# Graph message layer on one core: the atom stream goes through PSUM in eight parts a quad instead of four halves in SBUF

## The chip, the cores and the metric

The kernel runs on 1 core of one Trainium2 chip. The number that counts is the device time of one execution in microseconds. The kernel before took 1524.5 us, the median of 3 runs (1523.18 to 1525.46).

## The reference

`x` has 100,000 rows of 256 f32 values (the atoms), and there are 25,000 edges with a source, a destination, 64 attributes and a weight. With `ssp(v) = softplus(v) - log 2`:

```
h   = relu(layernorm(x))
Wij = (ssp(edge_attr @ Wf1 + bf1) @ Wf2 + bf2) * edge_weight
m   = segment_sum((h @ W_in2f)[dst] * Wij, src, 100000)
out = x + h + ssp(m @ Wo1 + bo1) @ Wo2 + bo2
```

## The kernel before

**Two passes.** The main loop runs over 49 quads. A quad is 512 edges (4 tiles of 128) and, beside them, 2048 rows of `x`: two groups of 1024, each loaded as 8 rows of 256 values a partition. In one turn the loop handles the edges of the quad (gather their rows of `x`, normalise, project, filter, multiply, sum rows of equal source, add them to `segment_sums` in DRAM) and streams the quad's 2048 rows: out = x + relu(layernorm(x)) + `lone_row`, where `lone_row` is what the last layer gives an atom without edges. After the loop a second pass (from line 677, 707 and 970 on) reads the 49 quads of sums, runs the output layer, and adds to the rows of `out` that have edges. The change touches only the main loop and a few lines of its set-up.

**How a quad is streamed.** SP loads a group into `xs` (a ring of XS = 4 groups, L264) and stores it from `hs` (a ring of HS = 2, L309). VectorE takes statistics of all 16 row blocks (`stream_stats`, L745) a quad ahead, and ScalarE writes relu(scale * x + bias) of 128x256 blocks from `xs` into `hs` (`norm_stream`, L441), in four halves of four blocks. For halves 0, 1 and 2 TensorE copies x into the PSUM tile `ps_u` (`copy_x`, L590: f32 matmuls with the identity) and adds `lone_row` there with two bf16 matmuls of 32 rows each (L593; three bf16 parts of the row sum to it). VectorE then adds `hs` and `ps_u` (`combine`, L920, 128x1024). Half 3 has no help from TensorE: VectorE adds `xs` (L923) and then `lone_row` (L926).

**What sets the order.** Every engine runs its instructions in the order written and waits on semaphores. The order of one turn is written out by hand: ScalarE from L465, TensorE from L659, VectorE from L929. TensorE handles the projection (L602), the filter (L622) and the merge (L654 to L656) of the quad before within the turn of this one. `stream_stats` of the next quad, four small steps for rstd and shift (`norm_1` to `norm_4`, VectorE) and `seed` (ScalarE) carry the statistics to the next turn.

**The queues.** SP waits for a group's combined halves, stores the group and then loads the group that comes 4 later into the freed place (L306 to L311). POOL issues, per quad, four gathers (L359) for the quad 4 later, four look-ups of a slot in a table (L367), and four adds into `segment_sums` (L377) in two pairs. A pair waits until ScalarE has written the merged rows (`rows_ready`, L460) and until all adds before it have landed (`added`). `xg` holds gathered rows of XG = 4 quads, `row_now` merged rows of RN = 4.

Of the kernel before, what the change touches and what calls it, by code (L numbers as in the profile page):

```python
# [6 lines left out]
P = 128  # L7
ATOMS, EDGES, F, R = 100000, 25000, 256, 64
KC = F // P
JT = 4  # L10
# [20 lines left out]
XS, HS, XG, RN, EN = 4, 2, 4, 4, 2  # L31
ONE_HOTS = 4
# [4 lines left out]
TENSOR_HALVES = (0, 1, 2)  # L37
# [4 lines left out]
def build(nc, x, src_cols, dst_cols, attr_t, weight_cols, w_in, wf1, bf1, wf2, bf2, wo1, bo1, wo2, bo2, out):  # L42
# [3 lines left out]
    with ctx:  # L46
# [159 lines left out]
        x_copied = sem("x_copied")  # L206
        x_added = sem("x_added")
        half_summed = sem("half_summed")
# [39 lines left out]

        def on_tensor(q, b):
            return b in TENSOR_HALVES  # L250

        def copies_before(q, b):
            return q * len(TENSOR_HALVES) + sum(1 for h in TENSOR_HALVES if h < b)

        def adds_before(q, b):
            return q * 4 + b - copies_before(q, b)

        @block.sync
        def _(sp):
# [66 lines left out]
        def _(pool):  # L326
# [54 lines left out]
            for q in range(XG):  # L381
                gather(q)
# [27 lines left out]
        def _(act):  # L410
# [13 lines left out]
            def norm_edges(q):  # L424
                act.wait_ge(norm_ready, q + 1)
# [8 lines left out]
            def norm_stream(q, half):  # L434
                h, a0 = half // 2, (half % 2) * 4
                g = 2 * q + h
                if half % 2 == 0 and g >= HS:
                    act.wait_ge(out_stored[g % HS], 16 * (g // HS))
                for a in range(a0, a0 + 4):
                    c = h * GA + a  # L440
                    ins = act.activation(hs[:, g % HS, a], xs[:, g % XS, a], ACT.Relu,  # L441
                                         bias=shift[:, q % 2, c:c + 1], scale=rstd[:, q % 2, c:c + 1])
                ins.then_inc(stream_normed, 1)
# [19 lines left out]
            act.wait_ge(weights_in[2], 16)  # L463
            seed(0)
            for q in range(QUADS):  # L465
                if q >= 2:
                    keep_rows(q - 2)
                norm_edges(q)
                norm_stream(q, 0)
                if q:  # L470
                    copy_proj(q - 1)
                norm_stream(q, 1)

# [6 lines left out]
                norm_stream(q, 2)  # L480
# [3 lines left out]
                norm_stream(q, 3)  # L484

                act.wait_ge(transposed, q + 1)
# [47 lines left out]
        def _(pe):  # L534
# [47 lines left out]
            def copy_x(q, b):  # L582
                h, a0 = b // 2, (b % 2) * 4
                g = 2 * q + h
                pe.wait_ge(x_loaded[g % XS], 16 * (g // XS + 1))
                last = [4 * n + i for n in (q - 1, q) for i in TENSOR_HALVES if 0 <= 4 * n + i < 4 * q + b]
                if last:
                    pe.wait_ge(half_summed, last[-1] + 1)
                for k in range(2):
                    pe.matmul(ps_u[:, k], ident[:, :], xs[:, g % XS, a0 + 2 * k:a0 + 2 * k + 2]  # L590
                              .rearrange("p a f -> p (a f)"), start=True, stop=False)
                for k in range(2):
                    ins = pe.matmul(ps_u[:, k], all_ones[bass.ts(k, BAND), :], flat(lone_parts[bass.ts(k, BAND), :, :]),  # L593
                                    start=False, stop=True)
                ins.then_inc(x_copied, 1)
# [51 lines left out]
            def merge(q):  # L647
                pe.wait_ge(covered, q + 1)
                pe.wait_ge(msg_ready, q + 1)
                e, m = equal[:, q % EN], msg[:, q % 2]  # L650
                rows = ps_f[:, :, :].rearrange("p k (a f) -> p (k a) f", f=F)
                for w in range(2):
                    o, j = w * PAIR_W, 2 * w
                    pe.matmul(rows[:, j], e[:, o:o + P], m[:, j], start=True, stop=False)  # L654
                    pe.matmul(rows[:, j], e[:, o + P:o + 2 * P], m[:, j + 1], start=False, stop=True)
                    pe.matmul(rows[:, j + 1], e[:, o + 2 * P:o + 3 * P], m[:, j + 1], start=True, stop=True  # L656
                              ).then_inc(merged, 1)

            for q in range(QUADS):  # L659
                if q:  # L660
                    project(q - 1)
                copy_x(q, 0)
                if q:
                    turn_row(q - 1)
                    filter_2(q - 1)
                filter_1(q)
                copy_x(q, 1)
                turn_edges(q)
                if q:
                    merge(q - 1)  # L670
# [392 lines left out]
```

## Time and profile before

| | |
|---|---|
| median of the runs | 1524.5 us (1523.18 to 1525.46) |
| the profiled execution | 1523.66 us, span 1521.9 us |
| TensorE matmul (PE) busy | 1423.4 us, 94% |
| VectorE (DVE) busy | 1188.3 us, 78% |
| POOL busy | 1050.9 us, 69% |
| ScalarE (ACT) busy | 950.3 us, 62% |
| main loop, L483 of the first quad to L483 of the last | 128.4 to 1074.6 us |
| HBM | read 163.21 MB, written 183.53 MB |

The chain of waits is put down 41% to PE, 18% to POOL, 15% to DVE and 9% to ACT. The shares of busy time are means over two passes with different limits, so the prediction reads a stretch in the middle of the main loop, 400 to 1000 us.

### The profile page before, as it was taken

The numbers are of one execution on the slowest core, as the hardware profiler recorded it, in microseconds if no ns is written. First come the engines' busy times: TensorE is split into PE (matmuls) and PEld (weight loads), VectorE is DVE, ScalarE is ACT, GpSimd is POOL, SyncE is SP. The second block draws the span as 40 slices with busy tenths as digits, with TensorE's granted clock in tenths as the row PEclk, the third lists the DMA queues.
The fourth block names the chain that finished last, engine by engine and source line by source line (L and its number), as shares of the span: only waits on it lengthen the run. The fifth ranks groups of instructions, "written<-read, shape, count | busy, mean of one in ns | idle before, by whom it ended". The sixth has DMA issues, their size and how long they took to land.

```text
span 1521.9 us, 20192 instructions
## 1 busy us (share of the span) xinstructions
PE 1423.4 (94%) x6107; PEld 914.1 (60%) x6107; DVE 1188.3 (78%) x3281; ACT 950.3 (62%) x1865; POOL 1050.9 (69%) x804
## 2 busy tenths in 40 slices
PE   7788999999999999999999999999679999999994
PEld 2225666666666666666666666666447766666663
DVE  8998999999999999999999999998325554454452
ACT  0005888888888878888888888888424444443331
POOL 5002677777777777777777777776528878888886
PEclk9989999999999999999999999999879999999997
DMA  9994899989998989899899998997547877777775
GB/s 312 341 308 148 267 272 278 281 275 276 270 277 271 271 276 277 271 276 278 271 275 278 281 276 269 279 272 227 108 117 137 137 131 140 140 139 139 140 110 58
DMA packets 143788, 348.09 MB, mean 229 GB/s; under 512 B 20960, under 2 KB 105920, under 8 KB 118592
## 3 DMA queue, kind: packets, MB, share of 16 engines
q1 hardware_dynamic: 71552, 268.78, 52.8%
q0 software_dynamic: 72128, 78.02, 30.7%
q8 instruction: 49, 0.80, 0.2%
q14 instruction: 59, 0.48, 0.1%
HBM read 163.21 MB, written 183.53 MB: 228 GB/s over the span
## 4 chain that ended last, share of the span: by engine, by line
PE 41%; POOL 18%; DVE 15%; issue 11%; ACT 9%; DMA 5%; SPq 0%; DVEq 0%; POOLq 0%; ACTq 0%
POOL out_rows L404 17%; PE ps_u L590 11%; PE ps_h L602 11%; PE ps_f L622 10%; ACT hs L441 6%; DVE hs L920 4%; DMA xs<-in_x 4%; PE ps_a L634 3%; DVE high_hot L799 3%; ACT h_t L490 3%; DVE low_hot L798 2%; PE ps_u L593 2%; DVE soft L944 2%; PE ps_a L610 2%; DVE stats L745 1%
## 5 line engine op out<-in xcount | busy, mean ns | idle before, releaser
L377 POOL DMA_INDIRECT segment_sums<-row_now,add_idx x196 | 318.7, 1626 | 154.8 <-DMA segment_sums<-row_now,add_idx 75.5
L441 ACT ACTIVATE hs<-xs,shift,rstd 128x256 f32<-128x256 f32 x784 | 404.5, 590 | 0.0
L404 POOL DMA_INDIRECT out_rows<-xg,out_idx x196 | 315.6, 1610 | 92.1 <-issue 64.2
L367 POOL DMA_INDIRECT look_now<-slot_table,look_idx x196 | 216.1, 1102 | 155.4 <-DMA slot_table<-slots_i 96.0
L590 PE MATMUL ps_u<-xs,ident 128*128 128x512 f32 x588 | 281.5, 601 | 2.2 <-DVE hs L920 2.2
L745 DVE BATCH_NORM_STATS2 stats<-xs 128x6 f32<-128x256 f32 x784 | 265.0, 411 | 7.2 <-DMA xs<-in_x 7.1
L359 POOL DMA_INDIRECT xg<-in_x,dst_i x196 | 194.6, 993 | 59.6 <-issue 56.2
L920 DVE TENSOR_TENSOR hs<-hs,ps_u 128x1024 f32<-128x1024 f32 x147 | 179.0, 1218 | 56.7 <-PE ps_u L593 42.5
L602 PE MATMUL ps_h<-w_in_s,h_t 128*128 128x256 f32 x784 | 183.9, 388 | 19.9 <-ACT h_t L490 19.9
L991 DVE TENSOR_SCALAR xs<-xs 128x1024 f32<-128x1024 f32 x49 | 36.2, 739 | 189.8 <-ACT xs L512 189.8
L622 PE MATMUL ps_f<-wf_s,soft 128*128 128x256 f32 x784 | 182.3, 386 | 0.0
L703 PE MATMUL ps_u<-wo_s,xs 128*128 128x256 f32 x784 | 179.1, 382 | 2.4 <-DVE xg L1008 2.4
L602 PEld LDWEIGHTS ps_h<-w_in_s,h_t 128*128 128x128 f32 x784 | 146.1, 191 | 52.6 <-ACT h_t L490 34.4
L590 PEld LDWEIGHTS ps_u<-xs,ident 128*128 128x128 f32 x588 | 107.6, 190 | 94.1 <-issue 89.0
L622 PEld LDWEIGHTS ps_f<-wf_s,soft 128*128 128x128 f32 x784 | 145.0, 190 | 28.8 <-issue 11.1
L703 PEld LDWEIGHTS ps_u<-wo_s,xs 128*128 128x128 f32 x784 | 146.4, 192 | 21.4 <-issue 3.2
L430 ACT ACTIVATE h_rows<-xg,shift,rstd 128x256 f32<-128x256 f32 x196 | 101.7, 589 | 66.6 <-DVE shift L792 66.6
L478 ACT ACTIVATE soft<-ps_a,bf_c 128x512 f32<-128x512 f32 x98 | 62.0, 683 | 74.4 <-PE ps_a L634 74.4
L512 ACT ACTIVATE xs<-ps_a,bo_c 128x512 f32<-128x512 f32 x50 | 31.6, 683 | 114.6 <-PE ps_a L692 114.6
L546 PE MATMUL ps_a<-high_hot,low_hot 128*128 128x392 f16 x392 | 84.8, 340 | 15.0 <-DVE high_hot L799 15.0
L512 ACT ACTIVATE xs<-ps_h,bo_c 128x512 f32<-128x512 f32 x48 | 30.3, 683 | 107.7 <-PE ps_h L692 107.7
L692 PE MATMUL ps_a<-hs,wo_s 128*128 128x512 f32 x200 | 91.9, 603 | 1.2 <-ACT hs L504 1.2
(131 smaller groups left out, 2137.6 us busy)
## 6 DMA issues: line engine op xcount, KB each, us to landing
xs<-in_x SPq DMA_DIRECT2D x98, 1024.0 KB, 7.8
out_rows<-hs SPq DMA_DIRECT2D x98, 1024.0 KB, 5.1
segment_sums<-zeros SPq DMA_DIRECT2D x5, 5280.0 KB, 38.7
row_now<-segment_sums SPq DMA_DIRECT2D x49, 528.0 KB, 3.9
attr<-in_attr_t SPq DMA_DIRECT2D x49, 128.0 KB, 8.8
xg<-in_x,dst_i POOLq DMA_INDIRECT x196, 3.3
look_now<-slot_table,look_idx POOLq DMA_INDIRECT x196
segment_sums<-row_now,add_idx POOLq DMA_INDIRECT x196
```

The lines of the kernel that those rows point to most:

```text
L359: pool.indirect_dma_start(xg[:, q % XG, j], None, x[:, :], at(dst_i[:, c:c + 1])).then_inc(gathered[q % XG], 16)
L367: pool.indirect_dma_start(look_now[:, q % 4, j:j + 1], None, table[:, :], at(look_idx[:, c:c + 1])).then_inc(looked[q % 4], 16)
L377: pool.indirect_dma_start(sums[:, :], at(add_idx[:, q % RN, j:j + 1]), row_now[:, q % RN, j], None, compute_op=ALU.add).then_inc(added, 16)
L404: pool.indirect_dma_start(out[:, :], at(out_idx[:, q % 4, j:j + 1]), f_out_rows[:, q % 4, j], None, compute_op=ALU.add).then_inc(out_added ...
L430: ins = act.activation(h_rows[:, j], xg[:, q % XG, j], ACT.Relu, bias=shift[:, q % 2, c:c + 1], scale=rstd[:, q % 2, c:c + 1])
L441: ins = act.activation(hs[:, g % HS, a], xs[:, g % XS, a], ACT.Relu, bias=shift[:, q % 2, c:c + 1], scale=rstd[:, q % 2, c:c + 1])
L590: pe.matmul(ps_u[:, k], ident[:, :], xs[:, g % XS, a0 + 2 * k:a0 + 2 * k + 2] .rearrange("p a f -> p (a f)"), start=True, stop=False)
L602: ins = pe.matmul(rows[:, j], h_t[:, k, bass.ts(j, P)], w_in_s[:, k], start=(k == 0), stop=(k == KC - 1))
L622: ins = pe.matmul(ps_f[:, w, bass.ts(j % 2, F)], soft[:, k, bass.ts(j, P)], wf2_s[:, k], start=False, stop=(j % 2 == 1 and k == KC - 1))
L703: ins = pe.matmul(rows[:, j], f_soft_rows[:, q % 2, k, bass.ts(j, P)], wo2_s[:, k], start=(k == 0), stop=(k == KC - 1))
L745: ins = dve.bn_stats(stats[:, q % 2, h * GA + a], xs[:, g % XS, a])
L920: dve.tensor_tensor(flat(out_rows), flat(out_rows), flat(ps_u[:, :, :]), ALU.add).then_inc(half_summed, 1)
```

## The change

Halves become eight parts of two blocks each, and `ps_u` is used as two banks in turn (part n in bank n % 2). For each part ScalarE writes the two relu blocks straight into PSUM, TensorE adds `lone_row` with one bf16 matmul of all 128 rows (`add_lone`), and VectorE adds PSUM and `xs` into `hs` (`combine`, 128x512). The identity copies of x (L590) and the two SBUF-only adds of half 3 (L923, L926) are gone. ScalarE may write part n once VectorE has read part n - 2 (`part_summed`). Before the loop two matmuls open the banks, and `lone_parts` has its three parts in rows 0, 1 and 2 instead of twice in bands of 32. The wait for a free place in `hs` moves from ScalarE to VectorE, that for the next quad's rstd and shift from the edges to part 0, and the order within a turn is new on the three engines. `merge` is split in two. `GATHER_QUADS` makes the gathers per quad a formula; with 49 - 4 = 45 quads it gives 16 gathers ahead and 4 in each of the first 45 turns, which are those of before. In the diff below removed lines of the functions printed above are left out for length.

```diff
--- before.py
+++ after.py
@@ -29,12 +29,12 @@
 OUT_TRASH = -(-(ATOMS + 1) // P) * P
 OUT_ROWS = OUT_TRASH + 2 * QE
 XS, HS, XG, RN, EN = 4, 2, 4, 4, 2
+GATHER_QUADS = QUADS - 4
 ONE_HOTS = 4
 SETUP_AT = 120
 LOG2 = math.log(2.0)
 EPS = 1e-5
 EXP_CAP = 2.0 ** 60
-TENSOR_HALVES = (0, 1, 2)
 BAND = 32
 assert GROUPS == 2 * QUADS and LOW * HIGH > ATOMS and SUM_ROWS == P * ZERO_STEPS * ZERO_A and HC <= P
 
...
                     g = 2 * q + h
-                    sp.wait_ge(half_summed, 4 * q + 2 * h + 2)
+                    sp.wait_ge(part_summed, 4 * (g + 1))
...
-            def gather(q):
-                if q >= XG:
+            def gathers_by(q):
+                return XG * JT + (TILES - XG * JT) * min(q, GATHER_QUADS) // GATHER_QUADS
+
+            def gather(t):
+                q, j = t // JT, t % JT
+                if q >= XG and j == 0:
                     wait_alone(edges_normed, q - XG + 1)
-                for j in range(JT):
-                    c = q * JT + j
-                    pool.indirect_dma_start(xg[:, q % XG, j], None, x[:, :], at(dst_i[:, c:c + 1])
-                                            ).then_inc(gathered[q % XG], 16)
+                pool.indirect_dma_start(xg[:, q % XG, j], None, x[:, :], at(dst_i[:, t:t + 1])
+                                        ).then_inc(gathered[q % XG], 16)
...
-                if q + XG < QUADS:
-                    gather(q + XG)
+                for t in range(gathers_by(q), gathers_by(q + 1)):
+                    gather(t)
...
+            def norm_stream(q, n):
+                g, k = 2 * q + n // 4, n % KC
+                part = 8 * q + n
+                if n == 0:
+                    act.wait_ge(norm_ready, q + 1)
+                if part < KC:
+                    act.wait_ge(lone_opened, 1)
+                else:
+                    act.wait_ge(part_summed, part - KC + 1)
+                for i in range(2):
+                    a = 2 * (n % 4) + i
+                    c = (n // 4) * GA + a
+                    ins = act.activation(ps_u[:, k, bass.ts(i, F)], xs[:, g % XS, a], ACT.Relu,
                                          bias=shift[:, q % 2, c:c + 1], scale=rstd[:, q % 2, c:c + 1])
                 ins.then_inc(stream_normed, 1)
...
+            act.wait_ge(weights_in[2], 16)
+            seed(0)
+            for q in range(QUADS):
+                if q:
+                    copy_proj(q - 1)
+                norm_stream(q, 0)
+                norm_stream(q, 1)
+                norm_edges(q)
+                norm_stream(q, 2)
+                norm_stream(q, 3)
+                first_exp(q)
+                norm_stream(q, 4)
+                copy_edges(q)
+                norm_stream(q, 5)
+                first_log(q)
+                norm_stream(q, 6)
                 if q + 1 < QUADS:
                     seed(q + 1)
-
-            keep_rows(QUADS - 2)
+                norm_stream(q, 7)
+                if q:
+                    keep_rows(q - 1)
...
+            for k in range(KC):
+                ins = pe.matmul(ps_u[:, k], all_ones[:, :], flat(lone_parts[:, :, :]), start=True, stop=True)
+            ins.then_inc(lone_opened, 1)
+
+            def add_lone(q, n):
+                pe.wait_ge(stream_normed, 8 * q + n + 1)
+                pe.matmul(ps_u[:, n % KC], all_ones[:, :], flat(lone_parts[:, :, :]), start=False, stop=True,
+                          skip_group_check=True).then_inc(lone_added, 1)
...
+            def merge(q, w):
+                if w == 0:
+                    pe.wait_ge(covered, q + 1)
+                    pe.wait_ge(msg_ready, q + 1)
...
                     project(q - 1)
-                copy_x(q, 0)
-                if q:
+                    add_lone(q - 1, 6)
                     turn_row(q - 1)
+                    add_lone(q - 1, 7)
                     filter_2(q - 1)
+                add_lone(q, 0)
+                add_lone(q, 1)
                 filter_1(q)
-                copy_x(q, 1)
+                add_lone(q, 2)
                 turn_edges(q)
-                if q:
-                    merge(q - 1)
-                copy_x(q, 2)
+                add_lone(q, 3)
+                if q:
+                    merge(q - 1, 0)
+                add_lone(q, 4)
+                if q:
+                    merge(q - 1, 1)
+                add_lone(q, 5)
             project(QUADS - 1)
+            add_lone(QUADS - 1, 6)
             turn_row(QUADS - 1)
+            add_lone(QUADS - 1, 7)
...
+            def combine(q, n):
+                g, a = 2 * q + n // 4, 2 * (n % 4)
+                if n % 4 == 0 and g >= HS:
+                    dve.wait_ge(out_stored[g % HS], 16 * (g // HS))
+                dve.wait_ge(lone_added, 8 * q + n + 1)
+                dve.tensor_tensor(flat(hs[:, g % HS, a:a + 2]), ps_u[:, n % KC], flat(xs[:, g % XS, a:a + 2]), ALU.add
+                                  ).then_inc(part_summed, 1)
...
+            for q in range(QUADS):
+                more = q + 1 < QUADS
+                if q:
+                    find_equal(q - 1)
+                if more:
+                    stream_stats(q + 1, 0, 0)
+                    stream_stats(q + 1, 0, 1)
+                combine(q, 0)
+                combine(q, 1)
+                if more:
+                    edge_stats(q + 1)
+                if q:
+                    message(q - 1)
                 combine(q, 2)
+                combine(q, 3)
+                cap_exp(q)
+                if more:
+                    stream_stats(q + 1, 1, 0)
+                combine(q, 4)
+                if more:
+                    stream_stats(q + 1, 1, 1)
+                    variance_terms(q + 1)
+                    variance_square(q + 1)
+                combine(q, 5)
+                if more:
+                    variance(q + 1)
+                soft_max(q)
                 if more:
                     norm_1(q + 1)
+                if q:
+                    find_rows(q - 1)
+                if more:
                     norm_2(q + 1)
+                combine(q, 6)
+                if more:
                     norm_3(q + 1)
+                combine(q, 7)
+                if more:
+                    norm_4(q + 1)
```

## Rows read from the trace of the kernel before

**Rows 1.** Windows: stretch, length, busy us by engine, clock, DMA share, GB/s.
```profile
12.00:70.00 58.00, 53.47 (x248) 15.53 (x246) 57.03 (x256) 0.20 (x1) 12.02 (x12) 1.00 1.07 351
70.00:80.00 10.00, 0.00 (x0) 0.00 (x0) 8.72 (x31) 6.54 (x14) 0.00 (x0) 0.54 1.09 341
400.00:1000.00 600.00, 586.97 (x2560) 383.39 (x2556) 556.12 (x1493) 491.91 (x1004) 454.86 (x366) 1.00 0.91 274
...
1090.00:1110.00 20.00, 1.01 (x5) 0.55 (x3) 0.00 (x0) 1.00 (x2) 8.71 (x6) 0.62 0.43 53
```

**Rows 2.** L483, once a quad: duration in ns, first and last start.
```profile
L483 ACT ACTIVATE soft<-soft x49: 1056/1057/1058, 128.4 to 1074.6; 128x1024 f32<-128x1024 f32 x49
```

**Rows 3.** TensorE's groups by form, 400 to 1000 us: busy us, mean ns.
```profile
L590 PE MATMUL ps_u<-xs,ident 128*128 128x512 f32 x368 | 176.2, 601 | 0.0
...
L593 PE MATMUL ps_u<-lone_parts,all_ones 32*128 32x512 bf16 x184 | 35.7, 385 | 0.0
```

**Rows 4.** Chain of waits, 600 to 660 us: start, us, what.
```profile
602.34 9.37 DMA xs<-in_x
611.73 2.40 DVE stats L745 x8
...
615.75 1.18 DVE equal L887 x7
...
618.10 1.91 PE ps_u L590 x4
620.02 0.34 PE ps_u L593 x2
...
633.00 3.65 PE ps_f L622 x16
```

**Rows 5.** POOL's groups, 400 to 1000 us: busy, mean ns, idle before, releasers.
```profile
L377 POOL DMA_INDIRECT segment_sums<-row_now,add_idx x122 | 197.8, 1621 | 71.0 <-DMA segment_sums<-row_now,add_idx 36.1 <-issue 34.9
...
L367 POOL DMA_INDIRECT look_now<-slot_table,look_idx x120 | 133.7, 1114 | 36.6 <-issue 31.7 <-ACT row_now L460 4.6 <-DMA segment_sums<-row_now,add_idx 0.3
L359 POOL DMA_INDIRECT xg<-in_x,dst_i x124 | 123.7, 997 | 37.8 <-issue 35.0 <-DMA segment_sums<-row_now,add_idx 2.7
```

**Rows 6.** Timeline, 600 to 645 us: start, us, engine, line.
```profile
628.39 1.22 DVE L923 TENSOR_TENSOR hs<-hs,xs 128x1024 f32<-128x1024 f32 x1
628.55 1.91 POOL L367 DMA_INDIRECT look_now<-slot_table,look_idx  x1 [0.30 <-ACT row_now L460]
629.52 0.17 DVE L792 SCALAR_TENSOR_TENSOR shift<-st_sum,rstd 128x20 f32<-128x20 f32 x1
```

**Rows 7.** VectorE's groups by form, 400 to 1000 us.
```profile
L920 DVE TENSOR_TENSOR hs<-hs,ps_u 128x1024 f32<-128x1024 f32 x91 | 110.8, 1218 | 31.2 <-PE ps_u L593 24.5 <-ACT hs L441 6.6
...
L951 DVE SCALAR_TENSOR_TENSOR soft<-ps_a,bf_c,soft 128x512 f32<-128x512 f32 x62 | 46.2, 745 | 0.0
...
L926 DVE TENSOR_TENSOR hs<-hs,lone_row 128x1024 f32<-128x1024 f32 x30 | 36.8, 1225 | 0.0
```

**Rows 8.** ScalarE's groups by form, 400 to 1000 us.
```profile
L441 ACT ACTIVATE hs<-xs,shift,rstd 128x256 f32<-128x256 f32 x489 | 252.4, 590 | 0.0
...
L452 ACT ACTIVATE proj<-ps_h,weight 128x256 f32<-128x256 f32 x120 | 45.9, 458 | 0.0
...
L478 ACT ACTIVATE soft<-ps_a,bf_c 128x512 f32<-128x512 f32 x62 | 39.2, 684 | 20.4 <-PE ps_a L634 20.4
```

**Rows 9.** DMA, 400 to 1000 us: packets, MB, share; us to landing.
```profile
q1 hardware_dynamic: 21801, 131.16, 63.7%
q0 software_dynamic: 27329, 32.77, 27.1%
...
xs<-in_x SPq DMA_DIRECT2D x61, 1024.0 KB, 7.8
```

**Rows 10.** Chain of waits behind the loop: start, us, what.
```profile
1114.91 5.61 PE ps_a L692 x8
...
1122.83 3.71 PE ps_h L692 x8
```

More of the change, by code:

```diff
@@ L380, in _ @@
             pool.wait_ge(weights_in[1], 16)
-            for q in range(XG):
-                gather(q)
+            for t in range(XG * JT):
+                gather(t)
             pool.wait_ge(keys_made, 1)
@@ L424, in norm_edges @@
             def norm_edges(q):
-                act.wait_ge(norm_ready, q + 1)
                 if q:
@@ L461, in keep_rows, with first_exp @@
                                    ps_f[:, w].rearrange("p (a f) -> p a f", f=F), ACT.Copy).then_inc(rows_ready, 1)
[L463 to L469, printed above, removed]
-                if q:
-                    copy_proj(q - 1)
-                norm_stream(q, 1)
+            def first_exp(q):
                 act.wait_ge(filt1_done, q + 1)
@@ L580, in _ @@
                 pe.wait_ge(weights_in[n], 16)
[L582 to L595, printed above, removed]
+            for k in range(KC):
[5 more added lines that the diff above has]
+                          skip_group_check=True).then_inc(lone_added, 1)
             def project(q):
@@ L645, in turn_edges @@
                 ins.then_inc(transposed, 1)
-            def merge(q):
-                pe.wait_ge(covered, q + 1)
-                pe.wait_ge(msg_ready, q + 1)
+            def merge(q, w):
+                if w == 0:
+                    pe.wait_ge(covered, q + 1)
+                    pe.wait_ge(msg_ready, q + 1)
                 e, m = equal[:, q % EN], msg[:, q % 2]
                 rows = ps_f[:, :, :].rearrange("p k (a f) -> p (k a) f", f=F)
[L652 to L657, printed above, removed]
+                o, j = w * PAIR_W, 2 * w
+                pe.matmul(rows[:, j], e[:, o:o + P], m[:, j], start=True, stop=False)
+                pe.matmul(rows[:, j], e[:, o + P:o + 2 * P], m[:, j + 1], start=False, stop=True)
+                pe.matmul(rows[:, j + 1], e[:, o + 2 * P:o + 3 * P], m[:, j + 1], start=True, stop=True
+                          ).then_inc(merged, 1)
             for q in range(QUADS):
@@ L739, in _, with stream_stats @@
             dve.wait_ge(key_step, 2)
-            def stream_stats(q, h):
+            def stream_stats(q, h, half):
                 g = 2 * q + h
                 dve.wait_ge(x_loaded[g % XS], 16 * (g // XS + 1))
-                for a in range(GA):
+                for a in range(half * 4, half * 4 + 4):
                     ins = dve.bn_stats(stats[:, q % 2, h * GA + a], xs[:, g % XS, a])
-                if h == 1:
+                if h == 1 and half == 1:
                     ins.then_inc(stats_made, 1)
@@ L818, in _ @@
             dve.tensor_tensor(filt_row[:, :], ps_f[:, 1, 0:F], bf2_row[:, :], ALU.add).then_inc(setup_done, 1)
-            stream_stats(0, 0)
             edge_stats(0)
-            stream_stats(0, 1)
+            for h in range(2):
+                for half in range(2):
+                    stream_stats(0, h, half)
             variance_terms(0)
@@ L838, in _ @@
             dve.wait_ge(setup_done, 3)
-            for n, (row, parts) in enumerate(((lone_row, lone_parts), (filt_row, filt_parts))):
+            for n, (row, parts, pick) in enumerate(((lone_row, lone_parts, ident), (filt_row, filt_parts, picks))):
                 dve.wait_ge(lone_step, 6 * n)
@@ L849, in _ @@
                 dve.wait_ge(lone_step, 6 * n + 4)
-                dve.scalar_tensor_tensor(out=lone_rest[:, :], in0=lone_mid[:, :], scalar=picks[:, 1:2],
+                dve.scalar_tensor_tensor(out=lone_rest[:, :], in0=lone_mid[:, :], scalar=pick[:, 1:2],
                                          in1=lone_sum[:, :], op0=ALU.mult, op1=ALU.add).then_inc(lone_step, 1)
@@ L853, in _ @@
                 for a in range(2):
-                    ins = dve.scalar_tensor_tensor(out=parts[:, a], in0=lone_low[:, :], scalar=picks[:, 2:3],
+                    ins = dve.scalar_tensor_tensor(out=parts[:, a], in0=lone_low[:, :], scalar=pick[:, 2:3],
                                                    in1=lone_rest[:, :], op0=ALU.mult, op1=ALU.add)
```

78 lines of the change are left out of this document (16 added, 62 removed).

## Prediction, written before the changed kernel was run

> **What bounds the kernel now.** I read the busy times of a stretch in the middle of the main loop first [rows 1], because the two passes have different limits: from 400 to 1000 us PE is busy 587.0 of 600 us, VectorE 556.1, ScalarE 491.9, POOL 454.9, and the DMA engines 0.91 of the time. TensorE bounds the loop. L483 runs once a quad, and its 49 starts give a period of (1074.6 - 128.4) / 48 = 19.71 us [rows 2]; within the stretch it is 19.6, since the 368 records of L590 are 12 a quad, 30.7 quads [rows 3]. The chain of waits says the same: it passes from PE work to PE work, with short pieces of VectorE and ScalarE and, now and then, a load of x of 9.37 us that ends just where the statistics want it [rows 4]. So I divide all sums of the stretch by 30.6 to get one quad: PE 19.2 us, VectorE 18.2, ScalarE 16.1, POOL 14.9, DMA 0.91 x 19.6 = 17.9.
>
> PE will lose much of its work, so the question is what stands next. POOL looks idle, but it isn't: the gaps put down to issue are 34.9 + 31.7 + 35.0 = 101.6 us [rows 5], 3.3 a quad, and they come with its instructions, as do the 4.6 us under ScalarE's name (0.15 a quad; one is the same 0.30 gap [rows 6]). That is 14.9 + 3.3 + 0.15 = 18.35 us a quad that POOL can't shed. What remains of 19.6 is the wait for earlier adds to land, 39.1 / 30.6 = 1.3 us. I take that wait for slack: POOL is 1.3 us quicker than the loop, runs ahead, and is held by its own adds, which land behind the 2 MB that SP has just issued.
>
> **The change, part by part.** All per quad.
>
> TensorE: three `copy_x` go. One takes 1.91 us for four passes of L590 and 0.34 for the pair of L593 [rows 4], together 3 x 2.25 = 6.7 us. Eight `add_lone` come. No row has a bf16 matmul of 128 rows x 512 columns. Half of the L593 pair is 0.17 us, and a pass of f32 with 512 columns 1.91 / 4 = 0.48: ends 1.4 and 3.8 us. I take 0.25 each, 2.0 us, nearer to L593, which has the same type and width. PE comes to 19.2 - 6.7 + 2.0 = 14.5 (13.9 to 16.3). It no longer bounds.
>
> VectorE: three L920, one L923 and one L926 go. They last 1.22 us [rows 7], but the next instruction starts 1.13 us after the start [rows 6], so 5 x 1.13 = 5.7 us. Eight adds of 128x512 come. Half of 1.13 is 0.57, and L951 with 512 columns from PSUM lasts 0.745 [rows 7]; I take 0.61, since the 0.09 of overlap stays and the fixed part doesn't halve: 4.9 us (4.6 to 6.0). VectorE comes to 18.2 - 5.7 + 4.9 = 17.4 (17.1 to 18.5).
>
> ScalarE: the sixteen L441 write PSUM instead of SBUF. No row writes PSUM from ScalarE. The nearest are L441 itself, 590 ns, L452, which reads PSUM at the same width, 458, and L478 with twice the columns, 684 [rows 8]. I leave 590; the ends are -2.1 and +1.5 us. ScalarE stays at 16.1 (14.0 to 17.6).
>
> POOL: the instructions and their order stay. But L367 averages 1.114 us against L359's 0.997 [rows 5], and the timeline shows why: a look-up of 1.91 us lies under L923 [rows 6]. L923 and L926 are the adds with both inputs in SBUF, and they go; the new add has one input in PSUM, like L920. I credit 4 x (1.114 - 0.997) = 0.47 us, so POOL's floor falls from 18.35 to 17.9 (17.9 to 18.35). The Trainium skill is of two minds here (SBUF — State Buffer, "Who interferes with whom"): an add with two SBUF inputs contends with GpSimd's reads, but descriptor generation is said to want the write interface, by inference, so that such an add would not hold a DMA's issue. The row speaks for the first; by the second POOL would stay at 18.35, and the time would be 48 x 0.45 = 22 us above my sum.
>
> DMA: not one byte changes, so the floor is 17.9 us of transfers per quad. The engines can be full for long: 12 to 70 us shows a share above 1 [rows 1]. SP's two bursts and POOL's packets (63.7% and 27.1% [rows 9]) add up to the 0.91 without overlap.
>
> Does the new order let the engines keep these floors? I lay VectorE's turn from 0: `find_equal` 1.35 and eight statistics 2.6 (from L887's 1.18 and L745's 2.40 and what the chain leaves out of them [rows 4]) bring it to parts 0 and 1 at 4.0. TensorE can start the filter of the quad before once ScalarE has kept its rows, some 0.9 us before VectorE's turn begins; 0.32 + 3.65 later [rows 4] `add_lone` 0 ends at about 3.4. That is 0.6 us early. Parts 2 and 3 are wanted at 7.7 (after edge statistics 1.3 and the message 1.1); ScalarE has written part 2 by 5.7. Part 4 is wanted at 10.8 and can be there at 9.6, since ScalarE writes it only when part 2 is read at 8.3. Parts 6 and 7 are wanted at 16.1 and 16.7, behind `project`, which ends at 15.1: early by 0.8 and 0.4. The turn closes at about 17.6. A group's load has from its combine to its statistics about the period less 8.3, 10.2 us at 18.5, against 7.8 in the median [rows 9] and 9.37 in the chain [rows 4]. All these covers are thin; if one tears, its lateness is added to VectorE's 17.4.
>
> So three floors lie together: VectorE 17.6, DMA 17.9, POOL 17.9. Three clocks this close don't interleave perfectly. Of POOL's 1.3 us of landing waits I leave half, 0.6, and take 17.9 + 0.6 = 18.5 us. The loop gains 48 x (19.71 - 18.5) = 58 us. The second pass is untouched. The start gets about 2 us dearer: the opening matmuls, and a first quad whose parts pass three engines with nothing to hide them. From the profiled execution's own 1523.66 us (span 1521.9, 1.8 around it; the median is 0.8 higher) that is 1523.7 - 58 + 2 = 1468 us.
>
> **Rivals.**
> (a) Landing waits stay whole. The adds must land in order, and a fuller DMA lands them no sooner. For it: 36.1 us of waits today [rows 5], and 17.9 us of transfers in an 18.5 us turn. Against: today they fit the slack exactly. Period 17.9 + 1.3 = 19.2, or 18.35 + 1.3 = 19.65 if the look-ups don't get quicker: 1523.7 - 24 + 2 = 1501, or 1523, no change.
> (b) A thin cover tears, or the look-ups stay slow by the rule above: 18.9 to 19.1 us, 1487 to 1496.
> (c) Slower: the round trip through two banks. A part goes ScalarE (about 1.08 us) to TensorE (0.4) to VectorE (0.7), and only then is its bank free, so a pair that VectorE reaches early costs it up to 1.5 us. Today it waits 24.5 us for L593 [rows 7], 0.8 us a quad, at a single visit. With four pair visits at 0.8 the period is 17.4 + 3.2 = 20.6 and the time 1523.7 + 43 + 2 = 1569. It decides from 19.7 - 17.4 = 2.3 us of such waits a quad. Against it stands the turn laid out above, with every part ready early.
> (d) TensorE's clock falls. Where PE stood idle, in 70 to 80 us and in 1090 to 1110, the granted clock was 0.54 and 0.62 [rows 1], partly at 1.2 instead of 2.4 GHz, and eight passes of L692 took 5.61 us instead of 3.71 [rows 10]. In the new loop PE is free 4 us of 18.5, in pieces below about 1 us, where those stretches held 10 us and more. If it fell, 14.5 x 5.61 / 3.71 = 21.9 us a quad, 1523.7 + 105 + 2 = 1631; it decides above a ratio of 1.36. The Trainium skill has a rule that speaks for it (TensorE: Matmul & The Clock Gate, "A second HAM failure mode: psum-queue depth-cycling"): turning through banks makes TensorE idle briefly and often, and the clock swings. Today's trace, at 1.00 over 600 us, can't show it.
> (e) Better than forecast: the floors hold to 0.2 us, 18.1 us, 1448.
>
> **How the numbers follow.** Forecast (18.2 to 18.8 us, 1453 to 1482) 0.50; (a) 0.15, a third of it at no change; (b) 0.18; (c) 0.08; (d) 0.03; (e) 0.06. The range takes in the forecast, (e) and (b), and most of (a): 1448 to 1512. A measurement of this kernel tells about 0.2%, 3 us, from no change. Faster: 0.50 + 0.10 + 0.18 + 0.06 = 0.84; same 0.05; slower 0.11.
>
> **What would show it.** L483 from first to last: 48 x 18.5 = 888 us instead of 946. PE busy at 75 to 80% of the loop at clock 1.00, VectorE at 94%, DMA share 0.95 to 0.98. The look-ups at 1.0 us like the gathers. ScalarE's relu at 590 ns or less, `add_lone` spaced at 0.25. VectorE idle below 0.5 us a quad before `combine`. The forecast is wrong if VectorE waits over 1 us a quad for `add_lone` or for x, if POOL's landing waits stay at 1.3 us, or if the granted clock leaves 1.00.

## The result

The changed kernel takes 1510.97 us in the median of 8 runs (1506.48 to 1517.52), the one before 1524.83 in the same runs: a ratio of 0.9913, 95% interval 0.9896 to 0.993. It is 14 us faster, where 56 were forecast. That lies just inside the range of 1448 to 1512, at the end that rival (a) put there and not near the forecast of 1468. The profiled execution has a span of 1507.3 us. One run further down, of g3, was in a slower state with a lower clock, and is left out of the median there.

First the windows of the changed kernel over the same 400 to 1000 us (columns as in [rows 1]), and its groups there, by form:

```profile
400.00:1000.00 600.00, 488.95 (x2276) 358.89 (x2274) 527.43 (x1594) 493.31 (x1013) 441.26 (x369) 0.93 0.90 276
```

```profile
L438 ACT ACTIVATE ps_u<-xs,shift,rstd 128x256 f32<-128x256 f32 x492 | 254.8, 560 | 76.5 <-DVE hs L927 68.7 <-DVE shift L800 6.5
L370 POOL DMA_INDIRECT segment_sums<-row_now,add_idx x124 | 201.7, 1627 | 87.0 <-DMA segment_sums<-row_now,add_idx 53.5 <-issue 33.4
...
L927 DVE TENSOR_TENSOR hs<-ps_u,xs 128x512 f32<-128x512 f32 x246 | 162.5, 681 | 12.6 <-PE ps_u L593 12.5
L360 POOL DMA_INDIRECT look_now<-slot_table,look_idx x124 | 123.2, 994 | 37.8 <-issue 37.2 <-DMA segment_sums<-row_now,add_idx 0.6
...
L593 PE MATMUL ps_u<-lone_parts,all_ones 128*128 128x512 bf16 x247 | 95.3, 403 | 44.9 <-ACT ps_u L438 43.8
...
L760 DVE BATCH_NORM_STATS2 stats<-xg 128x6 f32<-128x256 f32 x124 | 43.4, 413 | 45.1 <-DMA xg<-in_x,dst_i 45.1
```

PE fell from 587.0 to 489.0 us, VectorE's wait for `ps_u` from 24.5 to 12.5 us: the change does what it says. The look-ups fell from 1114 to 994 ns [rows 5]. But in the middle of the loop it turns as slowly as before. By the prediction's own count, L470 first to last, the loop takes 923.5 us (129.4 to 1052.9), where 888 was forecast and 946 stood before. Between the adds of the 9th quad and of the 45th the period is 19.61 us; before it was 19.66. Two waits fill the room that TensorE left: the adds wait 53.5 us for earlier adds to land (36.1 before; from the end of a pair's issue its landing takes 5.9 us for the first pair of a turn and 4.7 for the second, 3.8 and 6.2 before), and the statistics of gathered rows (L760) wait 45.1 us for gathers, where the kernel before shows no such wait.

From 600 to 660 us the chain of waits of the changed kernel has neither TensorE nor VectorE left in it; half of it is adds on their way to landing (start, us, what):

```profile
604.40 1.48 POOL segment_sums L370
605.88 0.67 issue
606.54 7.29 DMA segment_sums<-row_now,add_idx
...
614.65 0.28 POOL segment_sums L370
```

An issue of adds, 7.29 us until it has landed, the next issue. I call **lag** the time from the end of ScalarE's copy of a quad's first merged rows (L457, before L460) to POOL's first add of them. In the kernel before it stands at 4 to 6 us all through the loop. In the changed kernel it climbs to 13 us within five turns and stays at 12 to 14. The last add comes 15.5 us earlier than before (1088.6 instead of 1104.1 us), and this is the gain of the run: the first add comes 3 us earlier, the next eight turns take 7 us less, while the lag builds up, the 36 turns behind them 2 us and the last ones 4.

The timeline shows what it means that the lag stops there (start, us, engine, line, idle before):

```profile
595.48 1.62 POOL L370 DMA_INDIRECT segment_sums<-row_now,add_idx  x1 [1.85 <-DMA segment_sums<-row_now,add_idx]
...
600.42 1.41 DVE L760 BATCH_NORM_STATS2 stats<-xg 128x6 f32<-128x256 f32 x4 [3.10 <-DMA xg<-in_x,dst_i]
...
604.18 0.34 SPq L300 DMA_DIRECT2D out_rows<-hs  x1
```

VectorE waits 3.10 us for a gather, so the parts behind it and SP's next burst come later. Measured from the end of a quad's last gather issue to its first use by VectorE (28 turns in the middle), the kernel before has 14.3 us, the changed one 6.6; in half of those turns it uses the rows within 0.6 us of their landing.

### The profile page after: what moved, and what is told of

Read it like the earlier page. It is cut to its first block, busy times and chain, and to the rows that moved or that the text cites. A ratio compares the mean times of both kernels' runs of the same rounds, so it can differ in the third digit from the quotient of the medians.

```text
span 1507.3 us, 19167 instructions
## 1 busy us (share of the span) xinstructions
PE 1254.0 (83%) x5619; PEld 864.6 (57%) x5619; DVE 1131.8 (75%) x3428; ACT 945.8 (63%) x1865; POOL 1031.0 (68%) x804
## 3 DMA queue, kind: packets, MB, share of 16 engines
q0 software_dynamic: 72128, 78.02, 30.6%
## 4 chain that ended last, share of the span: by engine, by line
POOL 33%; issue 27%; DMA 23%; DVE 12%; PE 2%; ACT 1%; POOLq 0%; SPq 0%; DVEq 0%; ACTq 0%
DMA segment_sums<-row_now,add_idx 23%; POOL out_rows L397 18%; POOL look_now L360 7%; POOL segment_sums L370 5%; POOL xg L352 3%; DVE high_hot L807 3%; DVE low_hot L806 2%; DVE stats L753 2%; DVE hs L927 1%; DVE stats L760 1%; ACT ps_u L438 0%; PE ps_a L700 0%; DMA wf_s<-in_wf 0%; DVE msg L919 0%; DVE equal L896 0%
## 5 line engine op out<-in xcount | busy, mean ns | idle before, releaser
L438 ACT ACTIVATE ps_u<-xs,shift,rstd 128x256 f32<-128x256 f32 x784 | 406.1, 561 | 154.6 <-DVE hs L927 96.9
L360 POOL DMA_INDIRECT look_now<-slot_table,look_idx x196 | 195.1, 996 | 151.1 <-DMA slot_table<-slots_i 91.7
L927 DVE TENSOR_TENSOR hs<-ps_u,xs 128x512 f32<-128x512 f32 x392 | 259.0, 681 | 24.7 <-PE ps_u L593 24.3
L593 PE MATMUL ps_u<-lone_parts,all_ones 128*128 128x512 bf16 x392 | 151.3, 403 | 71.9 <-ACT ps_u L438 70.0
L601 PE MATMUL ps_h<-w_in_s,h_t 128*128 128x256 f32 x784 | 178.4, 381 | 0.0
L601 PEld LDWEIGHTS ps_h<-w_in_s,h_t 128*128 128x128 f32 x784 | 150.6, 192 | 22.3 <-issue 1.0
L621 PEld LDWEIGHTS ps_f<-wf_s,soft 128*128 128x128 f32 x784 | 144.9, 190 | 28.8 <-issue 11.1
L653 PE MATMUL ps_f<-msg,equal 128*128 128x256 f32 x196 | 77.4, 484 | 87.0 <-DVE msg L919 86.9
L760 DVE BATCH_NORM_STATS2 stats<-xg 128x6 f32<-128x256 f32 x196 | 68.6, 412 | 63.3 <-DMA xg<-in_x,dst_i 63.3
L593 PEld LDWEIGHTS ps_u<-lone_parts,all_ones 128*128 128x128 bf16 x392 | 39.6, 101 | 129.5 <-ACT ps_u L438 119.9
L653 PEld LDWEIGHTS ps_f<-msg,equal 128*128 128x128 f32 x196 | 41.8, 234 | 112.9 <-issue 109.7
```

Source lines behind the costliest of these rows:

```text
L360: pool.indirect_dma_start(look_now[:, q % 4, j:j + 1], None, table[:, :], at(look_idx[:, c:c + 1])).then_inc(looked[q % 4], 16)
L438: ins = act.activation(ps_u[:, k, bass.ts(i, F)], xs[:, g % XS, a], ACT.Relu, bias=shift[:, q % 2, c:c + 1], scale=rstd[:, q % 2, c:c + 1])
L593: pe.matmul(ps_u[:, n % KC], all_ones[:, :], flat(lone_parts[:, :, :]), start=False, stop=True, skip_group_check=True).then_inc(lone_added, 1)
L601: ins = pe.matmul(rows[:, j], h_t[:, k, bass.ts(j, P)], w_in_s[:, k], start=(k == 0), stop=(k == KC - 1))
L621: ins = pe.matmul(ps_f[:, w, bass.ts(j % 2, F)], soft[:, k, bass.ts(j, P)], wf2_s[:, k], start=False, stop=(j % 2 == 1 and k == KC - 1))
L927: dve.tensor_tensor(flat(hs[:, g % HS, a:a + 2]), ps_u[:, n % KC], flat(xs[:, g % XS, a:a + 2]), ALU.add).then_inc(part_summed, 1)
```

## The experiments

Periods are taken like the 19.61 above. Unless said otherwise each is the changed kernel with one edit, and the times are medians of 4 runs (10 in f3). Letters of theories are those of the expectations.

**Two tables** (e1). A pair of adds no longer waits for the pair just before it, only for the one before that, which went to the same table. The second table isn't read, so what is added there is left out of the result. The places that wait for `added` elsewhere change with it and are left out here.

```diff
-                if 2 * q + w > 0:
-                    wait_alone(added, (2 * q + w) * 32)
+                if q > 0:
+                    wait_alone(added[w], q * 32)
...
-                    pool.indirect_dma_start(sums[:, :], at(add_idx[:, q % RN, j:j + 1]), row_now[:, q % RN, j], None,
-                                            compute_op=ALU.add).then_inc(added, 16)
+                    pool.indirect_dma_start((sums, sums_2)[w][:, :], at(add_idx[:, q % RN, j:j + 1]), row_now[:, q % RN, j], None,
+                                            compute_op=ALU.add).then_inc(added[w], 16)
```

> Changed kernel, but the two pairs of adds of a quad go to two tables, so that a pair waits for the pair before the last one instead of for the last. The second table is left out of the result. Bytes, issues and all engines' work stay. Theory L (POOL is held by its own adds, each pair behind the landing of the last): the waits of 1.75 us a quad at L370 go, POOL's period falls from 19.6 to about 17.9, the loop is then held by VectorE at 17.3 to 17.9, and the time falls by 40 us or more, to 1455 to 1475. Theory D (the DMA engines are full, the adds wait because all transfers do): the wait moves to the x loads or gathers, the period stays within 0.3 of 19.6 and the time within 10 us of 1511. Theory E (round trip of the banks): no change.

1426.85 us (ratio to before 0.9365, 0.9348 to 0.9382), period 17.99. The period came out as theory L had it, and the time fell by 84 us, further than its 1455 to 1475. The adds hardly wait for adds:

```profile
L372 POOL DMA_INDIRECT segment_sums<-row_now,add_idx x140 | 228.4, 1631 | 42.7 <-issue 38.4 <-DMA segment_sums<-row_now,add_idx 2.7 <-ACT row_now L460 1.5
```

So the DMA engines aren't full at 19.6 us (theory D falls), and the round trip through the banks isn't the limit either. Waiting for adds takes part in it.

**The same on the kernel before** (e2).

> The kernel before the change with the two tables of e1 (the second is left out of the result). If TensorE alone held it, no change but a few us at the loop's end where adds are waited for one by one: 1512 to 1525. If the add waits held it as well, under 1500.

1517.95 us (0.9950, 0.9933 to 0.9967), period 19.68. Here the freed time turned into a wait for ScalarE's rows, 40.8 us, and PE stayed at 587.5 us:

```profile
L379 POOL DMA_INDIRECT segment_sums<-row_now,add_idx x122 | 218.9, 1794 | 68.8 <-ACT row_now L463 40.8 <-issue 28.0
```

TensorE did bound the kernel before, and POOL's landing waits there were slack, as the prediction had it. That both kernels turn at 19.6 has two different causes.

**Two gathers fewer** (e4; from the fifth quad on tiles 2 and 3 of a quad keep stale rows).

```diff
-                pool.indirect_dma_start(xg[:, q % XG, j], None, x[:, :], at(dst_i[:, t:t + 1])
-                                        ).then_inc(gathered[q % XG], 16)
+                if q < XG or j < 2:
+                    pool.indirect_dma_start(xg[:, q % XG, j], None, x[:, :], at(dst_i[:, t:t + 1])
+                                            ).then_inc(gathered[q % XG], 16)
...
-                dve.wait_ge(gathered[q % XG], 64 * (q // XG + 1))
+                dve.wait_ge(gathered[q % XG], 64 + 32 * (q // XG))
```

> Changed kernel with two of the four gathers of a quad left out from the fifth quad on (their rows stay stale). POOL issues 2.6 us less a quad, DMA moves 0.26 MB less of 5.4. Theory I (POOL is bound by its issue time alone): the period falls by 2.6 us to 17.3 or so. Theory L (landing of the last pair): the pair behind the shortened stretch waits longer, the waits at L370 grow from 1.75 to 3 us or more, and the period falls by less than 1.2 us. Theory D: it falls by the 0.9 us of transfers that go.

1405.77 us in one run, period 17.18. No theory came out whole. Theory I had the period (about 17.3) but not its reason, since POOL isn't bound by its issue: its waits at the adds grew, to 77.4 us in the stretch, or 2.2 a turn. Theory L had them grow, though to 3, and the period was to fall by less than 1.2 us, where it fell by 2.4; theory D had 0.9.

```profile
L371 POOL DMA_INDIRECT segment_sums<-row_now,add_idx x139 | 223.1, 1605 | 111.0 <-DMA segment_sums<-row_now,add_idx 77.4 <-issue 30.9 <-ACT h_rows L423 2.7
```

The lag is back at 4 us and VectorE waits for no gather. So landing waits alone are not the cost; here they are slack again, and 17.2 us is what VectorE, ScalarE and TensorE need in the new order.

**A ring of six quads** (e3: XG 6 instead of 4, so also 3.8 gathers a turn instead of 4).

> Changed kernel with a ring of six quads of gathered rows instead of four: 8 gathers more ahead of the loop, and 3.8 instead of 4 a quad in it. Theory L: POOL's period falls only by the 0.2 us of issue, partly eaten by its wait; the other engines run further ahead until the look-ups hold them (lag of POOL from 13 to about 15 us), and the time falls by 3 to 10 us. Theory G (the ring of gathered rows itself is what holds the loop, since VectorE waits 45 us for gathers): the period falls by 1 us or more and the time by 40 us.

1473.75 us (0.9673, 0.9654 to 0.9692), period 18.63. Theory L's 3 to 10 us missed; theory G, that the ring itself holds the loop, asked for 1 us a turn and 40 us, and 0.98 and 37 were measured. The lag stops at 12 to 15 us, as before, but now VectorE waits 31.3 us for look-ups and 14.5 for gathers, and the adds wait 31.4 us. Did the room do it, or the fewer gathers?

**More room with the same ring** (f1). Each turn gathers for the quad 5 later, whose place is free by then, and looks up for the quad 3 later. The edit of the gathers is the one shown for g1 below; that of the look-ups, with one `look(2)` more before the loop:

```diff
-                if q + 2 < QUADS:
-                    look(q + 2)
+                if q + 3 < QUADS:
+                    look(q + 3)
```

> Changed kernel with the ring of gathered rows still at four quads, but each turn of POOL gathers for the quad 5 later instead of 4 (its place is free by then) and looks up for the quad 3 later instead of 2. The same instructions, only earlier by a turn. Theory P (the ring pins POOL's lag at 12.8 us, where its adds land behind SP's bursts and VectorE waits for gathers, each holding up the other): with 19 us more room neither holds; the engines run at 17.3 to 18 us a quad early on, POOL at 18.0 to 18.7, and the time is 1455 to 1480. Theory L (POOL's own landing waits are 1.75 us a quad wherever it stands): POOL's period stays at 19.4 to 19.6 and the time at 1500 to 1511.

1506.06 us (0.9865, 0.9836 to 0.9894), period 19.68. Theory P, which I held then, fell, and the time is the one that theory L gave: the lag went on to 31 us and more, and there the gathers held VectorE again, 48.4 us in the stretch. Early look-ups with a ring of eight (f2):

> Changed kernel with eight quads of gathered rows, so 16 gathers move ahead of the loop and 3.65 are left in a turn, and look-ups a turn earlier. By POOL's issue alone 16 x 1.28 = 20 us less in the loop than with the ring of four: 1435 to 1465. If the ring of six had gained by the room and not by the fewer gathers, it is within 10 us of the run with early gathers.

1477.57 us (0.9680, 0.9638 to 0.9722), outside both expectations (1435 to 1465, and within 10 us of f1). Turns 16 to 32 of it, where look-ups held at a lag of 31 to 34, took 18.5 us in the mean; from turn 33 to 44, when the spare gathers were used up, 19.3, and up to 21.6. And the early issue on the kernel before (f3):

> The kernel before the change with the same earlier gathers and look-ups. TensorE bounds it at 19.66 us a quad (98% busy), its POOL has slack: all theories say no change, 1520 to 1528. If POOL had held the kernel before too, it falls by 10 us or more.

1525.62 us (0.9999, 0.9990 to 1.0009): nothing, since TensorE holds that one.

**Only the gathers early** (g1). The ring of four, the look-ups where they were. It differs from the changed kernel in two places:

```diff
-GATHER_QUADS = QUADS - 4
+GATHER_QUADS = QUADS - 5
...
-                return XG * JT + (TILES - XG * JT) * min(q, GATHER_QUADS) // GATHER_QUADS
+                return (XG + 1) * JT + (TILES - (XG + 1) * JT) * min(q, GATHER_QUADS) // GATHER_QUADS
...
             look(1)
+            for t in range(XG * JT, (XG + 1) * JT):
+                gather(t)
```

> Changed kernel, ring of gathered rows at four quads, gathers a turn earlier (for the quad 5 later), look-ups as they were (for the quad 2 later). The same instructions in a turn as in the changed kernel. Theory K (what holds the loop decides its period: where VectorE waits for gathers, which land behind the adds and SP's bursts, each late one delays the next burst onto the next pair of adds, and turns of 18 and 21.5 us alternate; where the look-ups hold it, POOL runs at 18.4): the lag stays at 13 to 15 us, held by the look-ups, no waits for gathers, period 18.3 to 18.9, landing behind the first pair 4 to 4.6 us instead of 5.9, time 1465 to 1482. Theory N (the ring of six gained by its fewer gathers in the loop, and by its room or place in memory): no gain, 1500 to 1511.

1463.58 us (0.9598, 0.9581 to 0.9615), period 18.49, lag 13.7, landing behind the first pair 4.2 us. Theory K came out in the period, the lag, the landing and the missing waits for gathers; the time is 1.4 us below its 1465 to 1482. The groups of g1, by form, 400 to 1000 us:

```profile
L370 POOL DMA_INDIRECT segment_sums<-row_now,add_idx x132 | 212.3, 1608 | 61.4 <-issue 39.1 <-DMA segment_sums<-row_now,add_idx 22.3
...
L762 DVE BATCH_NORM_STATS2 stats<-xg 128x6 f32<-128x256 f32 x128 | 44.5, 407 | 0.0
...
L914 DVE TENSOR_TENSOR add_idx<-look_now,spare 128x4 int32<-128x4 int32 x33 | 5.4, 163 | 44.8 <-DMA look_now<-slot_table,look_idx 43.8
```

The lag is 13.7 us against 12.7 in the changed kernel, and the instructions of a turn are the same. What differs is what VectorE waits for, and with it 1.1 us a turn and 47 us in all. It still waits for the DMA, 43.8 us in 32.4 turns, all for look-ups, or 1.35 a turn. In the changed kernel it was 1.84 a turn: 45.1 us for gathers and, by the list of its waits (us, times, longest), 11.1 for look-ups, in 30.6 turns.

```profile
DVE add_idx L912 <- DMA look_now<-slot_table,look_idx: 11.1, 6, 3.1
```

A quad's last gather is issued 22.2 us before VectorE uses it, where it was 6.6. POOL's own wait for landings, which the prediction put at 0.6 us a turn, is 22.3 / 32.4 = 0.69 here.

**The lead kept to the end** (g4: ring of six, GATHER_QUADS = QUADS - 5) **and a ring of eight with it** (g6).

> Ring of six quads with the spare gathers spread over 44 turns instead of 45, so that a lead of five quads is left at the end. In the run with the ring of six the last quarter had turns of 21 us again, with the lead used up. Theory K: those go, 8 to 12 us less than with the plain ring of six: 1460 to 1468. Theory N: no difference, 1470 to 1478.

> Ring of eight quads, 3.7 gathers a turn, a lead of five quads at the end, look-ups for the quad 2 later. If each gather less takes its 1.28 us of issue from POOL's turn, the period is 18.1 to 18.2 against 18.5 with early gathers, and the time 1445 to 1455. If the wait for the landing fills what is saved, 1458 to 1466.

1461.44 us (0.9593, 0.9576 to 0.9609) and 1460.73 us (0.9583, 0.9563 to 0.9602), periods 18.48 and 18.39. Both times are as theory K and the second expectation of g6 had them. The late turns of 21 us went, as theory K wanted. Against g1 the fewer gathers in a turn gave at most 0.1 us of the 0.3 of issue saved, and the three times differ by less than their intervals tell apart.

**Smaller bursts.** In b2 SP stores and loads half groups; g3 has that and the early gathers; in e5 half of each group's rows isn't stored.

> Changed kernel, but SP stores and loads half a group at a time, as soon as its two parts are combined: four bursts of 1 MB a quad instead of two of 2 MB, the same bytes. Theory L with its cause in the bursts (POOL's packets wait until the burst in progress is through, 6 us at most, 3 with the halves): landing behind a pair falls by 1 to 2 us, the waits at L370 from 1.75 to under 0.7 us a quad, the period to 18.0 to 18.7, the time to 1460 to 1485. If landing doesn't depend on the size of the bursts, or SP's doubled issues cost, nothing changes: 1505 to 1515.

> Early gathers as in g1, and stores and loads by half groups as in b2. Theory K: shorter bursts delay a pair less, landing under 4.5 us for both pairs, but b2's trace has 0.8 us more of DMA transfers a quad (4 KB packets), 18.3 in all. The two together give 18.4 to 18.8 a quad, 1460 to 1480; if the transfers bind it is no better than g1.

> Changed kernel that stores only half of each group's rows (the other half is left out of the result): bursts of 1.5 MB instead of 2 MB, 3 us of transfers less a quad. Theory that the bursts make the adds late: landing behind both pairs falls by a us or more, the waits at L370 nearly go, the period is 17.3 to 18.1, the time 1410 to 1450. If adds take their 5 us to land by themselves, period and waits stay near 19.6 and 1.75.

b2 1496.72 us (0.9829, 0.9801 to 0.9858), period 19.13, landing behind the pairs 5.3 and 4.9 us instead of 5.9 and 4.7. That is between the two expectations: 14 us better than the changed kernel, and not the 25 to 50 that theory L gave. g3 1495.79 us (three runs, 1491.64 to 1504.29; ratio 0.9800, 0.9781 to 0.9820), period 19.31: 32 us worse than g1, no better than b2, and outside the expected 1460 to 1480. Its DMA share is 0.97 at 279 GB/s against g1's 0.94 at 289, so the same bytes keep the engines busy longer; VectorE waits 67.3 us for look-ups, and the second pair lands after 5.9 us instead of 4.7. Which of these makes g3 slow wasn't tried. e5 1504.36 us in one run, period 19.56, as the second expectation had it. With a DMA share of 0.79 the gathers still hold VectorE for 50.4 us, and the adds wait 48.3 us.

```profile
400.00:1000.00 600.00, 488.17 (x2274) 358.54 (x2273) 528.09 (x1598) 494.14 (x1015) 444.78 (x371) 0.93 0.79 224
```

With a quarter of the bytes of SP's bursts gone the loop is as slow as before, in this one run: the bytes alone don't make it slow.

**TensorE's clock** (k1: g1 with the four matmuls of the first filter layer run twice, before its longest wait).

> The kernel with early gathers, and the four matmuls of the first filter layer run twice (the same values again), right before TensorE's longest wait, of 2.1 us: 1.1 us more PE work a quad. Its granted clock fell to 1.2 GHz 15 times between 200 and 1000 us. Theory that the drops cost nothing, since PE is free for 3 us a quad: the clock rises or not, the time stays within 3 us of 1463.6. Theory that they cost: fewer drops and 5 us or more gained.

The windows of g1, then of k1:

```profile
400.00:1000.00 600.00, 502.99 (x2397) 367.44 (x2396) 550.70 (x1687) 520.33 (x1070) 462.14 (x384) 0.97 0.94 289
```

```profile
400.00:1000.00 600.00, 523.83 (x2670) 380.20 (x2669) 552.61 (x1696) 523.77 (x1077) 463.91 (x384) 1.00 0.95 291
```

The granted clock rose from 0.97 to 1.00, and the time is 1463.76 us against 1463.58, as expected for drops that cost nothing. The longer work and the higher clock together changed nothing: in this form TensorE isn't what the loop waits for.

**Early gathers and two tables** (m1).

> The kernel with early gathers, and the pairs of adds in two tables as in e1 (the second is left out of the result): neither gathers nor the order of the adds hold anything. By the prediction's floors (DMA 17.9, POOL's issue 17.9, VectorE 17.6) the period is 17.9 to 18.1. Measured since: 17.3 us of transfers a quad in e1, 17.2 us for the engines in e4. So 17.7 to 18.0 if POOL's issue binds, 1415 to 1430.

1425.70 us (0.9345, 0.9332 to 0.9358), period 18.09, DMA share 0.95. With neither gathers nor the order of adds in the way POOL's issue remains: many of its turns take 17.9 us, the prediction's floor, and the mean is in the 17.9 to 18.1 given first, just above the 17.7 to 18.0 given second. With two tables the early gathers are worth 1 us (e1 1426.85), with one they are worth 47: that speaks for a cost of late gathers by way of the waits for adds.

## Why the prediction failed

**What held.** TensorE bounded the kernel before (e2, f3). PE's price of `add_lone` was 0.25 us; in g1's trace the next matmul starts 0.23 us behind one in the median. PE as a whole is 489.0 / 30.6 = 16.0 us a quad, where 14.5 was put and 16.3 was the upper end (the clock had fallen to 0.93). VectorE's new add was put at 0.61, and the next instruction starts 0.60 behind it; its turn was put at 17.4 to 17.6, and a turn of the changed kernel that waits for nothing takes 17.24 us (L896 of two turns); e4 turns at 17.18.

```profile
613.14 0.34 DVE L896 SCALAR_TENSOR_TENSOR equal<-ps_a,src_f,mask 128x128 f32<-128x128 f32 x1
...
630.38 0.34 DVE L896 SCALAR_TENSOR_TENSOR equal<-ps_a,src_f,mask 128x128 f32<-128x128 f32 x1
```

ScalarE's relu took 560 ns for the 590 that I kept. The look-ups lost the 0.12 us each that was credited: the trace goes with the contention that the prediction read from L923, against what the Trainium skill infers (SBUF — State Buffer, "Who interferes with whom"). POOL's floor of 17.9 is what m1 shows. The DMA floor of 17.9 was a little high: e1, with all transfers, has a share of 0.95 at 18.0 us, 17.1.

**The step that failed** is the one that laid out the turn and its covers. It gave a margin to every part, to the load of x and to `project`, and none to the gathers, which VectorE needs 5.2 us into its turn (L896 at 613.14, L760 at 618.30). The sentence "Of POOL's 1.3 us of landing waits I leave half, 0.6" took POOL for a queue that may run as late as it likes. It may not: with four gathers per turn for the quad 4 later, a lag of about 13 us is all that the ring allows; with gathers and look-ups a turn earlier (f1) the gathers hold at 31 instead. The engines became 2.4 us a turn quicker than POOL with its waits, so the lag ran up to that bound in five turns, [rows 5] having shown POOL 1.3 us from its own limit. There VectorE takes the gathers of about every second turn as they land, and the landing isn't steady: behind the last issue of a quad it took 2.7 to 4.1 us in one turn and 6.8 to 7.6 in another (14 turns of the changed kernel, two with a missing record). The turns of POOL alternate between 18 and 21.5 us, with 3 to 5 and 7 to 8 us of landing behind the first pair. The term of 0.6 us measured 53.5 / 30.6 = 1.75, and 17.9 + 1.75 is close to the measured 19.61. The same trace fulfils two of the prediction's own signs of being wrong, landing waits of 1.3 us or more and a clock below 1.00.

**Rival (a)**, landing waits that stay whole, 19.2 to 19.65 us and 1501 to 1523, named the place and covers the measured 19.61 and 1511. It had 0.15, and its reason was only half right: it isn't a fuller DMA, since the same waits fall to 22.3 us in g1 with a higher share (0.94 against 0.90) and stay at 48.3 in e5 with a lower one. That the range of the prediction reaches as far as the measured time is owed to this rival and to no part of the forecast. With the gathers a turn earlier the kernel takes 1463.6 us, where 1468 was forecast, at the forecast 18.5 us a turn, with the landing waits at 0.69. The sum was right for a kernel that differs from this one in where four gathers are issued.

**Rival (b)** fell in both its parts: the look-ups take 994 ns, as the gathers did before (997), and VectorE's waits before `combine` are 12.5 / 30.6 = 0.4 us a quad. The cover that tore wasn't on its list. **Rival (c)**, the round trip of the banks, is refuted by e4: 17.18 us with the same banks. **Rival (d)**, the clock, was half there. It does fall, to 0.93 over the stretch, as the Trainium skill's rule on turning through banks said it might (TensorE: Matmul & The Clock Gate, "A second HAM failure mode: psum-queue depth-cycling"); k1 shows no cost of it in g1's form, where TensorE has room. In the changed kernel itself it wasn't tried.

**What stays open.** Why the landing times alternate when gathers hold the loop. In the 12 turns with complete records, the gathers landed in 6.8 to 7.6 us in the five where SP had issued a store 1.3 to 2.0 us before the end of their last issue, and in 2.7 to 4.1 in the seven where it came from 0.3 us before that end on. The traces say the same at other places. Of quads 12 to 43 of the changed kernel 28 have complete records: 12 landed in 6.6 to 7.6 us, with a store issued 1.3 to 2.1 us before, and 16 in 1.9 to 4.3. The kernel before has both kinds too (5.2 to 7.7 us with a store 0.7 to 1.4 before, under 3 with one from 0.2 before on), but there no one waits for the gathers. In g1 29 of 32 take 5.2 to 8.3 us, and nothing comes of it. So in all three a burst just ahead goes with late gathers, and only in the changed kernel does VectorE wait for them. That speaks for a loop of its own there: a late gather delays VectorE, which delays the burst onto the next pair of adds and its gathers. But a quarter fewer bytes in the burst change nothing (e5), and no run moved the burst alone, so this loop is argued and not shown.

## What to carry to other kernels

Before an engine is made quicker, list every producer that will then be behind, and give each the lag that its ring allows at the point of use, not only its throughput: here an engine with 1.3 us of slack became the limit, at the edge of its ring. Where something must hold a loop, look for the transfer whose lateness delays least. Here, in one pair of kernels, VectorE waits 1.35 us a turn for look-ups late in the turn, or 1.84 a turn mostly for gathers early in it, and the first is 47 us quicker. Freed slots in a ring can be filled as soon as the reader is done; one turn earlier needed no memory here.

## What the runs showed that I had not expected

- Two edits that each give more room (early gathers, early look-ups) are worth 47 us in the one and, together, 5 us in all (g1 1463.6, f1 1506.1, changed kernel 1511.0).
- Halving the size of transfers, 4 KB instead of 8 KB a partition, goes with more DMA time at equal bytes: a share of 0.97 for 279 GB/s in g3 and of 0.96 for 283 in b2, against 0.94 for 289 in g1.
- In e2 the adds took 1794 ns to issue instead of 1621, and the look-ups 973 instead of 1114: with the lag at 1 us the adds of POOL, not its look-ups, lie beside VectorE's adds of two SBUF inputs. In both kernels the slow issue is the one that falls beside such an add.

```profile
629.27 1.22 DVE L927 TENSOR_TENSOR hs<-hs,xs 128x1024 f32<-128x1024 f32 x1
```

```profile
629.70 2.28 POOL L379 DMA_INDIRECT segment_sums<-row_now,add_idx  x1 [1.34 <-ACT row_now L463]
```

Both are lines of e2's timeline, of VectorE and of POOL: the issue of adds that begins 0.43 us into the SBUF-only add takes 2.28 us.
